# Two mixture stages cut into parts by engine and put in a new order, with silu left in PSUM and identity transposes ahead of three waits

**Profile.** One profiled execution on the slowest core, in us unless ns is written; L12 is line 12 of the kernel. 1 busy time (PEld: TensorE's weight loads), 2 busy tenths in 40 slices (PEclk: granted clock), 3 DMA queues, 4 the chain that ended last, 5 costly groups with the idle time before them and its releaser, 6 DMA issues.

```text
span 1368.6 us, 23437 instructions
## 1 busy us (share of the span) xinstructions
PE 1240.7 (91%) x8000; PEld 1091.6 (80%) x8000; DVE 980.4 (72%) x2884; ACT 875.7 (64%) x2451; POOL 683.3 (50%) x704
## 2 busy tenths in 40 slices
PE   5899999999999999999957765999999999996785
PEld 3789999999999999999857754678878878885784
DVE  5676666666666666666755994778887878885696
ACT  3666666666666666666654531868878868776661
POOL 1734435243352534423437671657657657784453
PEclk9999999999999999999989887999999999999897
DMA  4000000000000000100020121000000000000001
GB/s 141 1 31 1 32 1 21 12 1 32 1 32 1 1 31 1 32 1 2 1 70 20 30 67 54 1 1 1 1 1 1 1 1 2 1 1 1 1 16 47
DMA packets 16631, 23.88 MB, mean 17 GB/s; under 512 B 5888, under 2 KB 13440, under 8 KB 15616
## 3 DMA queue, kind: packets, MB, share of 16 engines
q1 hardware_dynamic: 16512, 22.37, 5.1%
HBM read 20.27 MB, written 2.10 MB: 16 GB/s over the span
## 4 chain that ended last, share of the span: by engine, by line
PE 70%; DVE 16%; ACT 7%; POOL 4%; issue 2%; DMA 0%; POOLq 0%; DVEq 0%; ACTq 0%
PE bank L828 17%; PE bank L829 17%; PE bank L830 17%; PE bank L839 9%; PE bank L1075 5%; DVE m_oo L1593 2%; DVE stats L1352 1%; PE bank L834 1%; DVE bank L1430 1%; ACT a_probs L1150 1%; DVE OP_lo L1364 1%; PE bank L1044 1%; PE bank L912 1%; PE bank L890 1%; PE bank L1045 1%
## 5 line engine op out<-in xcount | busy, mean ns | idle before, releaser
L1759 POOL TENSOR_TENSOR a_probs<-a_probs,a_rinv 128x128 f32<-128x128 f32 (+3 forms) x256 | 184.4, 721 | 396.3 <-DVE a_rinv L1437 396.2
L1430 DVE CUSTOM_DVE_ANT_0 bank<-bank,mask 128x128 f32<-128x128 f32 (+3 forms) x512 | 247.9, 489 | 5.6 <-PE bank L830 5.4
L1150 ACT ACTIVATE a_probs<-bank,a_negmax 128x128 f32<-128x128 f32 (+3 forms) x256 | 135.2, 528 | 163.3 <-DVE a_negmax L1430 163.3
L1759 POOL TENSOR_TENSOR b_probs<-b_probs,b_rinv 128x256 f32<-128x256 f32 (+2 forms) x192 | 177.9, 945 | 108.5 <-DVE b_rinv L1437 104.6
L1150 ACT ACTIVATE b_probs<-bank,b_negmax 128x128 f32<-128x128 f32 (+3 forms) x256 | 135.6, 530 | 25.5 <-DVE b_negmax L1430 25.2
L1364 DVE TENSOR_TENSOR a_PTl<-bank,a_PTh 128x384 fp32r<-128x384 f32 (+2 forms) x256 | 116.0, 454 | 9.0 <-ACT a_PTh L1098 0.5
L1098 ACT ACTIVATE a_PTh<-bank 128x384 fp32r<-128x384 f32 (+2 forms) x256 | 105.1, 410 | 26.2 <-PE bank L839 25.7
L1098 ACT ACTIVATE b_PT<-bank 128x128 f32<-128x128 f32 (+3 forms) x256 | 108.1, 442 | 15.6 <-PE bank L839 15.5
L839 PE MATMUL bank<-ident_f,a_probs 128*128 128x128 f32 x640 | 111.9, 273 | 6.8 <-DVE a_PTl L1364 6.8
L828 PE MATMUL bank<-OP_hi,a_W_hi 128*128 128x512 f32 x256 | 107.6, 420 | 2.0 <-DVE OP_lo L1364 1.9
L839 PE MATMUL bank<-ident_f,b_probs 128*128 128x128 f32 x640 | 106.3, 279 | 2.6 <-ACT b_PT L1098 1.4
(11 more groups left out here) (192 smaller groups left out, 4158.0 us busy)
## 6 DMA issues: line engine op xcount, KB each, us to landing
raw<-wa SPq DMA_DIRECT2D x7, 1024.0 KB, 4.7
X<-x SPq DMA_DIRECT2D x4, 512.0 KB, 6.6
b_wo<-wout_b SPq DMA_DIRECT2D x4, 512.0 KB, 4.3
out<-X SPq DMA_DIRECT2D x16, 128.0 KB, 1.8
raw<-wa SPq DMA_DIRECT2D x4, 256.0 KB, 5.6
b_qbt<-wqb_t SPq DMA_DIRECT2D x8, 128.0 KB, 2.4
b_wqraw<-wqb_pe SPq DMA_DIRECT2D x8, 128.0 KB, 4.5
raw<-wmix SPq DMA_DIRECT2D x2, 384.0 KB, 4.3
```

What stands on the lines that cost most here:

```text
L1150: e.activation(probs[:, n % 2, i, 0:cols], bank[kb][:, 0:cols], ACT.Exp, bias=negmax[:, n % 8, i:i + 1], scale=-1.0, accum_out=rowsum[:, n ...
L1430: e.tensor_tensor_reduce(s_ap, s_ap, mask[:, SEQ - cols:SEQ], (-SCALE_A, -1.0)[w], 3.0e38, ALU.add, ALU.min, (a_negmax, b_negmax)[w][:, n ...
L1759: e.tensor_tensor(pr, pr, (a_rinv, b_rinv)[w][:, n % 8, i:i + 1].to_broadcast([P, cols]), ALU.mult).then_inc(normed[w].next(n, i), 1)
```

**Old kernel.**

| what | value |
|---|---|
| time, median of 3 runs | 1369.23 us (1368.45 to 1369.78) |
| the profiled execution's own time | 1370.44 us |
| its span | 1368.6 us |
| TensorE busy | 1240.7 us (91%) |
| VectorE busy | 980.4 us (72%) |
| ScalarE busy | 875.7 us (64%) |
| GpSimd busy | 683.3 us (50%) |
| mean granted clock of TensorE | 0.956 |

**Computes.**

```python
def mixture(x):                       # x: the layernorm of the stream; sequence axis is the batch of 4
    x_prev = pad(x, one step)[:, :l]
    x = silu(x_prev * conv_w[:, 0] + x * conv_w[:, 1])
    q, k, v, g = silu(x @ Wq), x @ Wk, x @ Wv, x @ Wg
    q, k = rotary(q), rotary(k)       # 16 heads of 8 (q, k) and 16 (v)
    logits = einsum('bhld,hdr->bhlr', v, router_w)           # r = 2
    scores = softmax(logits); onehot = one_hot(argmax(scores), 2)
    norm = 1 / cumsum(onehot)         # where positive
    q_exp = q * (scores * onehot) * norm; k_exp = k * onehot
    o = (tril(q_exp @ k_exp.T) * HDK ** -0.5) @ v
    o = (o - mean(o)) / sqrt(var(o) + EPS)
    return (silu(g) * o) @ Wout

x = x + attn_a(layernorm(x)); x = x + mixture(layernorm(x))
x = x + attn_b(layernorm(x)); x = x + mixture(layernorm(x))
```

**Modification.**

- A mixture's steps are cut by engine (norm into xn_act, xn_dve, norm and tap; conv into conv, silu and low; and so on), and both lists in `MIX_ORDER` are written anew in these finer parts.
- Silu writes the PSUM bank that held the turned chunk, and the low part is taken from that bank by VectorE, where GpSimd took it from SBUF. The bank is held until then.
- The router's two logits become one difference, made once in the weights; the per-chunk subtraction, negation and maximum go, tanh reads the difference itself, and its absolute value is taken in the coefficients. Single buffers get names in place of the list `small`.
- The factor SCALE_B moves from GpSimd's pass over the weights of attention B into the pass that masks its scores.
- TensorE transposes the identity 18 and 24 times ahead of its waits for chunks 0 and 1 of each mixture, and 60 times ahead of its wait for the last chunk's result in the second.

```diff
-MIX_K = MIX_LOGIT + 2 * MIX_H
+MIX_K = MIX_LOGIT + MIX_H
...
 MIX_ORDER = {
     0: (
-        ("norm", 0), ("conv0", 0), ("conv1", 0), ("norm", 1), ("gates", 0), ("conv0", 1), ("kv0", 0),
-        ("qk0", 0), ("conv1", 1), ("between", 0), ("kv1", 0), ("qk1", 0), ("route", 0), ("kv2", 0), ("kv3", 0),
...
+        "xn_act 0", "xn_dve 0", "norm 0", "norm 1", "tap 0", "conv0 0", "xn_act 1", "silu1 0", "conv1 0",
+        "silu0 0", "tap 1", "xn_dve 1", "xn_act 2", "low0 0", "gates 0", "low1 0", "conv0 1", "silu0 1",
+        "gate_silu 0", "silu1 1", "xn_dve 2", "conv1 1", "sign 0", "kv0 0", "low0 1", "low1 1", "count 0",
...
+        "out 2", "root 2", "y_high 2", "first 3", "square 3", "weigh 3", "root 3", "x 1", "total 3", "y_low 2",
+        "variance 3", "invert 3", "gated 3", "scale 3", "x 2", "between 3", "turn 3", "y_low 3", "out 3",
+        "y_high 3", "x 3",
...
+IDLE_TURNS = {0: 18, 1: 24, 3: 60}
...
+    def mixture(w):
+        for part in MIX_ORDER[w]:
+            name, c = part.split()
+            if name == "between":
+                do("b_weights", int(c))
+            else:
+                do("m_" + name, w, int(c))
...
+            def idle_turns(n, k):
+
+                for _ in range(n):
+                    e.transpose(bank[k][:, 0:P], ident_f[:, :], ident_f[:, :])
...
                 elif step == "m_norm":
                     w, c = k
+                    if c < 2:
+                        idle_turns(IDLE_TURNS[c], free_bank("m_turn", w, 0, 1))
                     q.wait_ge(*half_act.after(w, c))
                     q.wait_ge(*half_dve.after(w, c))
...
                 elif step == "m_turn":
                     w, c = k
+                    if (w, c) == (1, 3):
+                        idle_turns(IDLE_TURNS[c], free_bank(step, w, c, 0))
                     q.wait_ge(*y_made.after(w, c))
...
-                    e.activation(conv[:, f, :], conv[:, f, :], ACT.Silu).then_inc(silued.next(w, c, f), 1)
+                    e.activation(bank[kb][:, :], M["conv"][:, f, :], ACT.Silu).then_inc(silued.next(w, c, f), 1)
...
-                    copy(M["C_hi"][:, c % 3, f, :], conv[:, f, :]).then_inc(c_high.next(w, c, f), 1)
+                    copy(M["C_hi"][:, c % 3, f, :], bank[kb][:, :]).then_inc(c_high.next(w, c, f), 1)
...
+                elif step in ("m_low0", "m_low1"):
+                    w, c = k
+                    f = int(step[-1])
+                    kb = bank_of[("m_norm", w, c, f)][0]
+                    q.wait_ge(*c_high.after(w, c, f))
+                    remainder(M["C_lo"][:, c % 3, f, :], bank[kb][:, :], M["C_hi"][:, c % 3, f, :]).then_inc(
+                        c_low.next(w, c, f), 1)
...
-                    e.tensor_tensor(M["C_lo"][:, c % 3, f, :], M["conv"][:, f, :],
-                                    M["C_hi"][:, c % 3, f, :].bitcast(F32), ALU.subtract).then_inc(
-                                        c_low.next(w, c, f), 1)
...
-                    e.tensor_tensor(diff, LG[:, :, 0:MIX_H], LG[:, :, MIX_H:2 * MIX_H], ALU.subtract).then_inc(
+                    e.tensor_scalar(first, M["lg"][:, c % 2, :, :], 0.0, None, ALU.is_ge).then_inc(
                         routed.next(w, c, 0), 1)
                     q.wait_ge(*routed.after(w, c, 0))
-                    e.tensor_scalar(neg, diff, -1.0, None, ALU.mult)
-                    e.tensor_scalar(first, diff, 0.0, None, ALU.is_ge).then_inc(routed.next(w, c, 1), 1)
-                    q.wait_ge(*routed.after(w, c, 1))
-                    e.tensor_tensor(mag, diff, neg, ALU.max).then_inc(mag_made.next(w, c), 1)
...
-                    e.activation(M["small"][3][:, :, :], M["small"][2][:, :, :], ACT.Tanh,
-                                 scale=0.5).then_inc(prob_made.next(w, c), 1)
+                    e.activation(M["th"][:, :, :], M["lg"][:, c % 2, :, :], ACT.Tanh, scale=0.5).then_inc(
+                        prob_made.next(w, c), 1)
...
-                    e.tensor_tensor_reduce(s_ap, s_ap, mask[:, SEQ - cols:SEQ], (-SCALE_A, -1.0)[w], 3.0e38, ALU.add, ALU.min,
+                    e.tensor_tensor_reduce(s_ap, s_ap, mask[:, SEQ - cols:SEQ], (-SCALE_A, -SCALE_B)[w], 3.0e38, ALU.add, ALU.min,
...
-            def scale_and_split(src, dst, key):
-                e.tensor_scalar(src[:, :, :], src[:, :, :], SCALE_B, None, ALU.mult).then_inc(
-                    pool_split.next(*key, 0 if key != ("rest",) else 2), 1)
...
+            def split(src, dst, *key):
+
+                e.tensor_scalar(dst, src[:, :, :], 1.0, None, ALU.mult).then_inc(pool_split.next(*key, 0), 1)
+                q.wait_ge(*pool_split.after(*key, 0))
                 e.tensor_tensor(dst[64:128], src[64:128, :, :], dst[64:128].bitcast(F32), ALU.subtract).then_inc(
-                    pool_split.next(*key, 2 if key != ("rest",) else 4), 1)
+                    pool_split.next(*key, 1), 1)
```

More of the change, by code:

```diff
@@ L55 @@
[L55 to L59, removed]
@@ L211, in plan @@
     do("a_end")
+    do("rstd", 0, NT)
     do("m_begin", 0)
[L215 to L222, removed]
+    mixture(0)
     do("m_end", 0)
@@ L268, in plan @@
     do("b_end")
+    do("rstd", 0, NT)
     do("m_begin", 1)
-    do("rstd", 0, NT)
-    for name, c in MIX_ORDER[1]:
-        do("m_" + name, 1, c)
+    mixture(1)
     return steps
@@ L350, in mix_memory @@
             m["vv"] = al("vv", [P, 2, BATCH, MIX_DV])
-            m["lg"] = al("lg", [P, 2, BATCH, 2 * MIX_H])
+            m["lg"] = al("lg", [P, 2, BATCH, MIX_H])
             m["prod"] = al("prod", [P, PAIRS, MIX_DK])
             m["dots"] = al("dots", [P, 2, PAIRS, MIX_H])
-            m["small"] = [al(f"sm{i}", [P, BATCH, MIX_H]) for i in range(12)]
+            for n in ("first", "th", "cnt", "rcnt", "tmp", "pw", "var", "dev", "inv_dev"):
+                m[n] = al(n, [P, BATCH, MIX_H])
             m["same"] = al("same", [P, BATCH, BATCH, MIX_H])
@@ L460, in hybrid_program @@
             tally(n) for n in ("m_gates_made", "m_gates_kept", "m_kv_made", "m_v_kept", "m_qk_made", "m_dotted"))
-        routed, mag_made, prob_made = (tally(n) for n in ("m_routed", "m_mag_made", "m_prob_made"))
+        routed, prob_made, counted = (tally(n) for n in ("m_routed", "m_prob_made", "m_counted"))
         coef_step, coef_made, weighted, first_made, totalled = (
@@ L597, in hybrid_program @@
                 rings["cols"] = 0
+            elif step == "m_xn_act":
+                half_act.expect(*k)
+            elif step == "m_xn_dve":
+                half_dve.expect(*k)
             elif step == "m_norm":
-                half_act.expect(*k)
-                half_dve.expect(*k)
                 for f in range(KT):
-                    take((step, *k, f), f, convolved, *k, f)
+                    take((step, *k, f), f, c_low, *k, f)
                     mix_turned.expect(*k, f)
+            elif step == "m_tap":
+                for f in range(KT):
                     tapped.expect(*k, f)
             elif step in ("m_conv0", "m_conv1"):
-                f = int(step[-1])
-                for t in (convolved, silued, c_high, c_low):
-                    t.expect(*k, f)
+                convolved.expect(*k, int(step[-1]))
+            elif step in ("m_silu0", "m_silu1"):
+                silued.expect(*k, int(step[-1]))
+                c_high.expect(*k, int(step[-1]))
+            elif step in ("m_low0", "m_low1"):
+                c_low.expect(*k, int(step[-1]))
             elif step == "m_gates":
@@ L612, in hybrid_program @@
                     gates_made.expect(*k, l)
+            elif step == "m_gate_silu":
+                for l in range(BATCH):
                     gated.expect(*k, l)
@@ L625, in hybrid_program @@
                 dotted.expect(*k)
-            elif step == "m_route":
-                for j in range(4):
+            elif step == "m_sign":
+                for j in range(2):
                     routed.expect(*k, j)
-                mag_made.expect(*k)
+            elif step == "m_prob":
                 prob_made.expect(*k)
-                routed.expect(*k, "count")
+            elif step == "m_count":
+                for j in range(3):
+                    counted.expect(*k, j)
             elif step == "m_coef":
@@ L642, in hybrid_program @@
                     totalled.expect(*k, m_)
+            elif step == "m_square":
                 squared.expect(*k)
+            elif step == "m_gated":
                 gate_done.expect(*k)
             elif step == "m_variance":
-                for t in (var_summed, var_made, dev_made):
-                    t.expect(*k)
+                var_summed.expect(*k)
+                var_made.expect(*k)
+            elif step == "m_root":
+                dev_made.expect(*k)
+            elif step == "m_invert":
+                dev_inverted.expect(*k)
             elif step == "m_scale":
-                dev_inverted.expect(*k)
                 y_made.expect(*k)
@@ L653, in hybrid_program @@
                     take((step, *k, f), 2 + f, y_low, *k, f)
```

(91 more changed lines are left out.)

148 lines of the change are left out of this document (67 added, 81 removed), and 31 rows, old and new, of the table MIX_ORDER.

**After the run.** New time over old: 0.9911, so faster.

| what | before | after |
|---|---|---|
| time, median of 4 runs | 1369.51 us | 1357.2 us (1356.19 to 1357.94) |
| ratio of after to before | | 0.9911, 95% interval 0.9895 to 0.9926 |
| span of the profiled execution | 1368.6 us | 1355.3 us |
| VectorE busy | 980.4 us | 963.2 us |
| GpSimd busy | 683.3 us | 645.5 us |

A forecast was written before the change was run, and what follows sets the result against it. Both mixtures were taken as bound by chains through VectorE, ScalarE and GpSimd that starve TensorE. Terms 2 + 8 + 6 + 6 + 1 = 23 us, cut to 19 for overlap, gave 1350 us, range 1333 to 1365.

The forecast's parts named there:

- about 11.5 us for each mixture: Each mixture's share of the 23 us summed from faster starts, order, idle transposes and the SCALE_B move.
- 4 us off for overlap: Taken from the 23 us sum because savings partly overlap, VectorE binding in the middle; 19 us remained.
- SCALE_B's passes 1 us: Moving SCALE_B takes passes off GpSimd that are only partly on the path: 1 us.
- the hole at 755 us: First mixture, TensorE working 1.83 of 10 us; reordering was to win 8 of 16 us in this and another hole.
- A like operation took 0.68 us: Price for each low part as a VectorE read of PSUM, in place of 1.49 us on GpSimd.
- VectorE's work stays near what it was: In each mixture, 5.5 us of added low parts about equals what dropped routing passes and fewer GpSimd collisions return.
- The start of a mixture, forecast 1 us shorter each by the faster low part: Low part leaving GpSimd for VectorE shortens the chain of a mixture's start by about 1 us, 2 us in all.
- 6 us by order in the second mixture: Second mixture: of 12.4 us of TensorE waits left beside start and end chains, reordering wins 6 us.
- 3 us at its end by the clock: Second mixture's end: idle transposes let the last output products run at full clock, saving 3 us.
- Idle transposes: 6 us forecast: Filling TensorE's waits for full clock saves 1.5 us at each mixture's start and 3 us at the end.
- The way to the other side, 1374 us: Slower case, chance 0.10: VectorE 5.5 us fuller per mixture, held bank delaying turns, 102 idle transposes overrunning, some 5 us.

**Why the prediction was right in size and wrong in where.**

The forecast was 1350 us with a range of 1333 to 1365; 1357.2 us were measured. The direction was right and the gain, 12.3 us, is two thirds of the 19 forecast. The sum had about 11.5 us for each mixture and 4 us off for overlap. The profile puts 13.8 us into the first mixture and 0.6 us into the second, and takes 2.4 us back in attention A. So the total came near because a term that was too small and a term that was far too large met, which is luck.

**The main cause of the gain: new order and moved low parts together, and a shorter GpSimd queue, in the first mixture.** It went from 120.9 to 107.1 us. With the old order and the low parts on GpSimd, and everything else of the change kept, it took 114.0 us and the program 1365.1; so half of the 13.8 us, 6.9, belongs to order and move. They can't be parted: the new order with the low parts on GpSimd gave a program of 1372.9 us, the old order with them on VectorE 1379.8, neither 1365.1 and both 1357.2. Each alone makes the kernel slower than it was (1369.5 us). What the order does is read from the trace. Before, ScalarE normalised chunk 3 behind its squaring of chunk 0's sums, and so behind GpSimd's weighing of chunk 0; TensorE stood 9.1 us there. In the new order the normalising comes first (at 745.95 us, the squaring at 747.47), and that wait is gone, with the low parts on either engine. What the move does is to take the low parts out of GpSimd's queue, which runs in its order: in it, the low parts of chunks 2 and 3 stand behind the gating of chunks 0 and 1, which waits for VectorE's sums, and TensorE waits 7.3 us for them, of 11.4 us for low parts in all. The same queue holds 13.4 us of preparing attention B's weights ahead of the weighing of chunk 0. Without low parts ahead of them that work begins at 714.4 us, while GpSimd is idle anyway, and the weighing begins at 738.7 us; with them it begins at 744.6. Silu's place and the low part's were changed only together.

**The other half of it: passes that are gone.** I gave SCALE_B's passes 1 us. They were 2.77 and 2.34 us long and stood ahead of the weighing of chunk 0, on which the normalised chunk for TensorE hung. In the old order, without them, TensorE's wait there went from 9.1 to 4.6 us. That, with the 1.4 us that the idle transposes were worth in the new order, is most of the 6.9 us that are left without order and move. The passes by SCALE_B were not tried alone, so their share against that of the dropped routing passes is read from the trace and not shown by a run. This is the term that was too small: I had read the hole at 755 us as one of order alone, and did not look at what GpSimd was doing in it.

**"A like operation took 0.68 us", and VectorE's work stays near what it was: right in price, and not what the second mixture was waiting for.** The low part took 0.682 us on VectorE, against 1.49 on GpSimd. VectorE's busy time in the first mixture fell from 90.1 to 81.5 us and in the second from 77.5 to 68.9, among others because the dropped subtraction (5.8 and 3.6 us) and the shorter additions of the weighed values (4.1 and 4.7 us less) outweigh the low parts (5.3 us each time). But the second mixture is no shorter for the 8.6 us that VectorE was relieved of: its length was set by chains, and the order decides those.

**The start of a mixture, forecast 1 us shorter each by the faster low part: not shown.** The first product came 9.8 and 9.9 us behind the mixture's start where it had come 10.7 us behind it in both. But without the idle transposes it came after 11.4 and 10.4 us, so the low part alone brought nothing that was the same in both mixtures. VectorE's low parts of chunk 0 hold the banks that TensorE needs to turn chunk 1, and TensorE waits 3.8 us for them in the first mixture.

**The step that failed: 6 us by order in the second mixture, and 3 us at its end by the clock.** The order moved the waits and did not take them away. In the new order without idle transposes TensorE waited 11.7 us to turn normalised chunks, where it had waited 15.3, and not at all for VectorE's products, where it had waited 4.2; but it waited 19.2 us to turn results where it had waited 10.2. The kernel itself stands still anew at 1285 us (4.02 of 10 us busy; a wait of 6.0 us for a result that GpSimd scales) and 1325 us (3.93; 4.6 us, put down to VectorE's addition to X). At the end the new list has VectorE add chunk 2 to X ahead of the last chunk's sum, and there it waits 1.77 and 1.75 us for products at half clock. With this one pair exchanged the second mixture took 102.2 us and the program 1353.2. That shows 4.6 us that the change had at hand and gave back. What would fill the two new holes was not tried; they are the rest of what was missing from my 11.5 us.

**Idle transposes: 6 us forecast, 4.4 measured by taking them out, and only 3.4 of that in the mixtures.** At the start of the second mixture they worked: the granted clock of its first 10 us is 0.83 where it was 0.50. At the end they did not give what I had counted on. The 60 transposes ended 2.0 us before the result came, then came the wait for the split of the turned chunk, and the last 24 products took 5.49 us at half clock, as before. With the result earlier, so that the transposes ran into it, the same products took 3.13 us. The step was near in what a full clock is worth at the end (2.4 us, 3 forecast), and wrong in taking a wait that is filled at its beginning for one that ends at full clock. The Trainium skill, "TensorE: Matmul & The Clock Gate", section "What's actually happening", says that TensorE has two clocks, 1.2 and 2.4 GHz, and that the default is the slow one, which activity releases; these two runs agree, with 0.51 granted behind the wait and 1.00 behind the transposes.

**What the prediction did not name: attention A became 2.4 us longer.** The difference of the logits is taken by VectorE, where ScalarE had copied them before. VectorE stands 1.7 us for TensorE's small products there, everything behind it in its order comes late, and TensorE then waits 2.4 us for the low part of V. With VectorE taking the difference two slots later the first mixture began at 708.4 us and not at 710.3, and the program took 1354.3 us.

**The way to the other side, 1374 us, did not come.** It named VectorE's load, the held bank and 102 idle transposes running over. VectorE's load fell, as above. The held bank is in the trace, with the wait of 3.8 us. The transposes (144 in the whole program, 102 of them in the second mixture) ended ahead of what TensorE waited for in the two waits looked at, by 3.8 and 2.0 us. What does make this order slower than the kernel before is another: it needs the move, and with the low parts left on GpSimd it takes 1372.9 us.

**What to carry to other kernels.**

An order found for one division of work among engines can cost time under another: here moving one operation saved 15.7 us in one order and, at the one place tried, lost 14.8 us in another, so try an operation's move and the order together. When an engine's queue holds long work with no hurry, look at what stands in front of it and right behind it; a hole of TensorE with a wait for "issue" or ScalarE may be a GpSimd queue two steps back. Ahead of each wait in an engine's list, ask whether something that sets the end stands behind it, and place idle work for the clock at the end of a wait and not at its beginning.

**What the runs showed of the hardware.**

- TensorE can fall to half clock behind idle transposes too. In the first mixture of the kernel after they end at 715.4 us, and TensorE waits 3.8 us; the clock is still full from 718 to 720 us, and then the first products run at 0.61 and 0.53 of it for 4 us though TensorE is busy without a gap:

```profile
718.00:720.00 2.00, 0.88 (x7) 0.79 (x8) 1.29 (x2) 0.47 (x2) 2.00 (x2) 1.00 0.00 0
720.00:722.00 2.00, 2.00 (x10) 1.97 (x9) 1.49 (x3) 2.00 (x5) 2.00 (x1) 0.61 0.00 0
722.00:724.00 2.00, 2.00 (x8) 1.97 (x7) 1.05 (x2) 1.57 (x5) 1.92 (x2) 0.53 0.00 0
724.00:726.00 2.00, 2.00 (x13) 2.00 (x12) 0.00 (x0) 1.13 (x4) 0.85 (x1) 1.00 0.00 0
```

- ScalarE's silu of 128x512 took 601 ns into PSUM and 627 ns into SBUF, and the high part 598 ns from PSUM and 631 ns from SBUF: 0.03 us each, eight times a mixture. The Trainium skill, "ScalarE: Activation LUTs", section "Step-by-step: what each stage is for", says that PSUM is ScalarE's faster destination; the trace agrees, by 26 ns.
